# Loading the first four x tiles as half tiles on two queues, weight pieces 0 and 1 asked for first, and tokens 512 to 1023 of q, k, v in two halves of 256

**Profile.** How to read it: one execution, slowest core, us unless ns; L and a number is a source line. 1 busy time by engine, 2 the same in 40 slices (tenths; PEclk the granted TensorE clock), 3 DMA queues, 4 the chain that set the end, 5 groups by cost and what they waited for, 6 DMA issues and landing times.

```text
span 1151.7 us, 14458 instructions; the slowest of 8 cores (1148.6 to 1151.7 us)
## 1 busy us (share of the span) xinstructions
PE 1130.6 (98%) x5320; PEld 515.8 (45%) x5426; DVE 641.7 (56%) x605; ACT 268.1 (23%) x293; POOL 86.4 (8%) x171
## 2 busy tenths in 40 slices
PE   7899999999999999999999999999999999999998
PEld 3444444444444444444444444444444444444444
DVE  5741211466646673766467457656673655455566
ACT  3543333311131112112211221122112211111111
POOL 1010000000000000000000000000000000000000
PEclk9999999999999999999999999999999999999999
DMA  9573222253343343333333334333332225443512
GB/s 232 137 165 74 38 37 36 41 83 70 55 76 62 56 76 63 68 61 73 55 55 72 57 58 81 55 74 64 56 73 37 37 37 119 101 81 80 106 46 109
DMA packets 37012, 85.17 MB, mean 74 GB/s; under 512 B 5584, under 2 KB 5968, under 8 KB 36944
## 3 DMA queue, kind: packets, MB, share of 16 engines
q0 software_dynamic: 23040, 41.95, 25.2%
q1 hardware_dynamic: 13904, 42.30, 13.0%
HBM read 117.52 MB, written 8.65 MB: 110 GB/s over the span
## 4 chain that ended last, share of the span: by engine, by line
PE 97%; DMA 2%; issue 1%; DVE 0%; ACT 0%; SPq 0%; DVEq 0%; ACTq 0%; POOLq 0%
PE slot L347 80%; PE slot L304 14%; DMA ring<-w 1%; PE slot L362 1%; DMA xt<-x 1%; PE aux L314 1%; PE aux L296 1%; DVE abuf L596 0%; ACT xnb L411 0%; SPq L238 0%; DVE bn L483 0%; ACT qk L420 0%; DVE bn L484 0%; DVE abuf L600 0%; DVE mv L486 0%
## 5 line engine op out<-in xcount | busy, mean ns | idle before, releaser
L347 PE MATMUL slot<-xnT,ring 128*128 128x512 bf16 x4013 | 880.8, 379 | 4.4
L347 PEld LDWEIGHTS slot<-xnT,ring 128*128 128x128 bf16 x4096 | 400.7, 98 | 483.5 <-issue 0.4
L441 ACT ACTIVATE Cb<-slot,bt 128x1024 bf16<-128x1024 f32 x112 | 124.8, 1114 | 661.7 <-PE slot L347 661.7
L545 DVE SCALAR_TENSOR_TENSOR mask<-slot,bt,Mx 128x1024 uint16<-128x1024 f32 x112 | 143.7, 1283 | 165.7 <-PE slot L347 165.7
L558 DVE COPY_PREDICATED Fg<-mask,Cb 128x1024 bf16<-128x1024 uint16 x112 | 137.4, 1226 | 161.5 <-ACT Cb L441 161.5
L304 PE MATMUL slot<-xnT,ring 128*128 128x512 bf16 x750 | 169.9, 384 | 4.6 <-DMA ring<-w 3.3
L659 POOL DMA_DIRECT2D ring<-w x160 | 84.9, 531 | 1005.7 <-PE slot L347 811.8
L548 DVE SCALAR_TENSOR_TENSOR Mx<-slot,bt,Mx 128x1024 f32<-128x1024 f32 x112 | 143.8, 1284 | 12.8 <-DVE mask L545 1.4
L304 PEld LDWEIGHTS slot<-xnT,ring 128*128 128x128 bf16 x768 | 74.8, 99 | 95.1 <-issue 10.7
L506 DVE TENSOR_TENSOR prod<-qk 128x2048 bf16<-128x2048 bf16 x32 | 37.1, 1220 | 104.9 <-ACT qk L420 99.6
L420 ACT ACTIVATE qk<-slot,bt 128x512 bf16<-128x512 f32 x64 | 43.7, 685 | 62.0 <-PE slot L304 61.9
(11 more groups left out here) (42 smaller groups left out, 146.8 us busy)
## 6 DMA issues: line engine op xcount, KB each, us to landing
ring<-w POOLq DMA_DIRECT2D x160, 256.0 KB, 3.9
abuf<-awgt SPq DMA_DIRECT2D x64, 256.0 KB, 4.4
xt<-x SPq DMA_DIRECT2D x16, 512.0 KB, 10.6
xre<-xf SPq DMA_DIRECT2D x16, 512.0 KB, 8.2
out<-abuf SPq DMA_DIRECT2D x13, 512.0 KB, 4.7
out<-abuf SPq DMA_DIRECT2D x5, 256.0 KB, 2.0
awgt<-Aw SPq DMA_DIRECT2D x8, 32.0 KB, 1.9
out<-abuf SPq DMA_DIRECT2D x2, 128.0 KB, 1.9
```

What stands on the lines that cost most here:

```text
L347: mm = e.matmul(ps[:, q * 512:(q + 1) * 512], weight(i)[:, k, :], rows[:, k, tok:tok + 512], start=(k == 0), stop=(k == KC - 1))
L441: e.activation(dst, slot("c", h)[:], AF.Identity, bias=bt[:, col:col + 1]).then_inc(c_out, 1)
L545: e.scalar_tensor_tensor(out=mask[:, n % 2, :], in0=ps[:], scalar=bt[:, col:col + 1], in1=Mx[:, half, :], op0=ALU.add, op1=ALU.is_gt).then ...
```

**Timings so far.**

| what | value |
|---|---|
| time, median of 3 runs | 1153.77 us (1152.14 to 1154.37) |
| time of the profiled execution | 1153.37 us |
| its span, slowest of 8 cores | 1151.7 us (cores 1148.6 to 1151.7) |
| PE busy | 1130.6 us, 98% |
| DVE, ACT, POOL busy | 56%, 23%, 8% |
| mean DMA rate over the span | 74 GB/s |

**Computes.**

```python
xn = _layernorm(x, axis=-1)                        # x: (4, 4096, 1024) f32
q, k, v = split(xn @ Wqkv.T + bqkv)                # 16 heads of 64
s = softmax(q k / 8 over the 4 sequences) v @ Wproj.T + bproj
logits = (xn @ sel_w.T + sel_b).reshape(b, s, 1024, 8)
comp = xn @ comp_w[n].T + comp_b[n]                # 8 components
g = silu(the component whose logit is largest)
out = x + s * g
```

**Change tried.** Tiles 0 to 3 are each loaded as two halves of 64 rows, one from SyncE's queue and one from ScalarE's. Pieces 0 and 1 are asked for without a wait, the next six behind tiles 1, 2, 2, 5, 8, 8 (before: pieces 0 to 7 behind tiles 1, 2, 3, 4, 5, 6, 9, 11). The loads of tiles 7, 8 and 12 wait also for pieces 1, 4 and 5. For the first six pieces the tokens 512 to 1023 are worked in two blocks of 256, so there are 102 units and evictions and not 96, and the tables of transposes and scalings are laid out anew. Four of the 28 warm-up matmuls go.

```diff
+LOADED_BEHIND = {7: 1, 8: 4, 12: 5}
+ASKED_BEHIND = (None, None, 1, 2, 2, 5, 8, 8)
+BLOCKS = [(0, 512), (512, 256), (768, 256), (1024, 512), (1536, 512)]
...
-TURNED = {(0, 2): (4, 5), (0, 3): (6,), (0, 4): (7,), (1, 0): (8,), (1, 1): (9,), (1, 3): (10,), (1, 4): (11,),
-          (2, 0): (12,), (2, 1): (13,), (2, 3): (14,), (2, 4): (15,)}
-SCALED = {(0, 1): (4, 5), (0, 2): (6,), (0, 3): (7,), (0, 4): (8,), (0, 5): (9,), (1, 1): (10,), (1, 2): (11,),
-          (1, 4): (12,), (1, 5): (13,), (2, 1): (14,), (2, 2): (15,)}
...
+TURNED = {(0, 3): (4,), (0, 4): (5,), (1, 0): (6,), (1, 3): (7,), (1, 5): (8,), (2, 1): (9,), (2, 3): (10,), (2,
+          5): (11,), (3, 0): (12,), (3, 2): (13,), (3, 3): (14,), (3, 4): (15,)}
+SCALED = {(0, 2): (4,), (0, 4): (5,), (0, 5): (6,), (1, 0): (7,), (1, 2): (8,), (1, 3): (9,), (1, 5): (10,), (2,
+          1): (11,), (2, 2): (12,), (2, 3): (13,), (2, 5): (14,), (3, 0): (15,)}
...
     def sync_program(e):
...
-            e.dma_start(out=xt[:, t % NXT, :], in_=x_h[nn, rows, :]).then_inc(x_in[t % NXT], 16)
+            if t in LOADED_BEHIND:
+                e.wait_ge(w_in[LOADED_BEHIND[t]], 16)
+            if t < NSPLIT:
+                load_half(e, t, 0)
+            else:
+                e.dma_start(out=xt[:, t % NXT, :], in_=x_h[nn, rows, :]).then_inc(x_in[t % NXT], 16)
...
+    def load_half(e, t, half):
+        nn, rows = rows_of(t)
+        e.dma_start(out=xt[half * 64:half * 64 + 64, t, :],
+                    in_=x_h[nn, rows.start + half * 64:rows.start + half * 64 + 64, :]).then_inc(x_in[t], 16)
...
-                mm = e.matmul(qkv_bank(u), weight(i)[:, k, :], xnT[:, k, tb * 512:(tb + 1) * 512],
+                mm = e.matmul(qkv_bank(u)[:, 0:n], weight(i)[:, k, :], xnT[:, k, at:at + n],
...
-        warm_up(28)
+        warm_up(24)
...
+        for t in range(NSPLIT):
+            load_half(e, t, 1)
         e.wait_ge(const_ok, 6)
         e.activation(std[:, NT:NT + 1], eps_t[:], AF.Sqrt)
...
             if i < NRING:
-                t = (1, 2, 3, 4, 5, 6, 9, 11)[i]
-                e.wait_ge(x_in[t % NXT], 16 * (t // NXT + 1))
+                if ASKED_BEHIND[i] is not None:
+                    x_wait(e, ASKED_BEHIND[i])
```

More of the change, by code:

```diff
@@ L25 @@
 NXT = 7
+NSPLIT = 4
 NRING = 8
-NQKV = 96
+NQKV = 102
 NH = 128
@@ L89, in gate_at, with blocks_of, qkv_unit, last_unit @@
     return g // 16, g % 16
-def qkv_unit(c, comp, tb):
-    if c < 2:
-        return tb * 6 + c * 3 + comp
-    return 24 + (c - 2) * 12 + comp * 4 + tb
-TURNED = {(0, 2): (4, 5), (0, 3): (6,), (0, 4): (7,), (1, 0): (8,), (1, 1): (9,), (1, 3): (10,), (1, 4): (11,),
-          (2, 0): (12,), (2, 1): (13,), (2, 3): (14,), (2, 4): (15,)}
-SCALED = {(0, 1): (4, 5), (0, 2): (6,), (0, 3): (7,), (0, 4): (8,), (0, 5): (9,), (1, 1): (10,), (1, 2): (11,),
-          (1, 4): (12,), (1, 5): (13,), (2, 1): (14,), (2, 2): (15,)}
[L104 to L111, removed]
+LOADED_BEHIND = {7: 1, 8: 4, 12: 5}
+ASKED_BEHIND = (None, None, 1, 2, 2, 5, 8, 8)
+BLOCKS = [(0, 512), (512, 256), (768, 256), (1024, 512), (1536, 512)]
+WHOLE = [(0, 512), (512, 512), (1024, 512), (1536, 512)]
+def blocks_of(c):
+    return BLOCKS if c < 2 else WHOLE
+def qkv_unit(c, comp, b):
+    if c < 2:
+        return b * 6 + c * 3 + comp
+    return len(BLOCKS) * 6 + (c - 2) * 12 + comp * 4 + b
+def last_unit(c, comp):
+    return qkv_unit(c, comp, len(blocks_of(c)) - 1)
+TURNED = {(0, 3): (4,), (0, 4): (5,), (1, 0): (6,), (1, 3): (7,), (1, 5): (8,), (2, 1): (9,), (2, 3): (10,), (2,
+          5): (11,), (3, 0): (12,), (3, 2): (13,), (3, 3): (14,), (3, 4): (15,)}
+SCALED = {(0, 2): (4,), (0, 4): (5,), (0, 5): (6,), (1, 0): (7,), (1, 2): (8,), (1, 3): (9,), (1, 5): (10,), (2,
+          1): (11,), (2, 2): (12,), (2, 3): (13,), (2, 5): (14,), (3, 0): (15,)}
+def turned_behind(b, i):
+    return TURNED.get((b, i), ())
+def scaled_ahead(b, i):
+    return SCALED.get((b, i), ())
 def build_program():
@@ L231, in rows_of, with x_wait @@
         return t // 4, slice((t % 4) * 128, (t % 4) * 128 + 128)
+    def x_wait(e, t):
+        e.wait_ge(x_in[t % NXT], 16 * (t // NXT + 1) + (16 if t % NXT < NSPLIT else 0))
     def sync_program(e):
@@ L297, in tile_transposes, with qkv_matmuls @@
             tr.then_inc(tr_pe, 1)
-        def qkv_matmuls(c, comp, tb):
-            u, i = qkv_unit(c, comp, tb), c * 3 + comp
+        def qkv_matmuls(c, comp, b):
+            u, i = qkv_unit(c, comp, b), c * 3 + comp
+            at, n = blocks_of(c)[b]
             if u >= 6:
@@ L371, in tensor_program @@
             warm_up((5, 5, 1, 3)[t])
-        for tb in range(4):
-            e.wait_ge(tr_out, 4 * tb + 4)
+        for b, (at, n) in enumerate(BLOCKS):
+            e.wait_ge(tr_out, (at + n) // 128)
             for i in range(6):
-                if tb == 0:
+                if b == 0:
                     weight_wait(i)
-                qkv_matmuls(i // 3, i % 3, tb)
-                for t in turned_behind(tb, i):
+                qkv_matmuls(i // 3, i % 3, b)
+                for t in turned_behind(b, i):
                     tile_transposes(t)
@@ L412, in normalize, with qkv_evict @@
                          bias=nmr[:, t:t + 1]).then_inc(xn_ok, 1)
-        def qkv_evict(c, comp, tb):
-            u = qkv_unit(c, comp, tb)
+        def qkv_evict(c, comp, b):
+            u = qkv_unit(c, comp, b)
+            at, n = blocks_of(c)[b]
             e.wait_ge(qkv_pe, u + 1)
@@ L418, in qkv_evict @@
                 e.wait_ge(prod_ok, (c - 2) * 4)
-            dst = vT[:, c, tb * 512:(tb + 1) * 512] if comp == 2 else qk[:, c % 3, comp, tb * 512:(tb + 1) * 512]
-            e.activation(dst, qkv_bank(u), AF.Identity, bias=bt[:, c * 3 + comp:c * 3 + comp + 1]).then_inc(qkv_out, 1)
+            dst = vT[:, c, at:at + n] if comp == 2 else qk[:, c % 3, comp, at:at + n]
+            e.activation(dst, qkv_bank(u)[:, 0:n], AF.Identity, bias=bt[:, c * 3 + comp:c * 3 + comp + 1]).then_inc(qkv_out, 1)
         def ffn_evict(h):
@@ L458, in scalar_program @@
         e.wait_ge(bt_in, 16)
-        for tb in range(4):
+        for b in range(len(BLOCKS)):
             for i in range(6):
-                for t in scaled_ahead(tb, i):
+                for t in scaled_ahead(b, i):
                     normalize(t)
@@ L464, in scalar_program @@
                         square_root(t + 2)
-                qkv_evict(i // 3, i % 3, tb)
+                qkv_evict(i // 3, i % 3, b)
         for c in range(2, NC):
@@ L479, in statistics @@
             b = bn6[:, t % 2, :]
-            e.wait_ge(x_in[t % NXT], 16 * (t // NXT + 1))
+            x_wait(e, t)
             if t >= 2:
@@ L501, in products @@
             c, n = j // 4, j % 4
-            e.wait_ge(qkv_out, qkv_unit(c, 1, 3) + 1)
+            e.wait_ge(qkv_out, last_unit(c, 1) + 1)
             if j >= 4:
@@ L654, in gpsimd_program @@
                 if j < 24:
-                    e.wait_ge(qkv_pe, qkv_unit(j // 3, j % 3, 3) + 1)
+                    e.wait_ge(qkv_pe, last_unit(j // 3, j % 3) + 1)
                 else:
```

**Predicted.** The prediction took TensorE to bound the kernel, busy 98% of the span, with loads setting the pace before 42 us. It summed 7.7 - 1 - 0.9 - 2 = 3.8 us won, so 1149.9 us, range 1146.3 to 1154.0 us.

**Effect.** About level: a run takes 0.23% less time than it did.

| | before | after |
|---|---|---|
| time, median of 18 runs each | 1153.68 us | 1150.78 us |
| ratio, with its 95% interval | | 0.9977 (0.9970 to 0.9984) |
| spans of the 8 cores, profiled execution | 1148.6 to 1151.7 us | 1147.0 to 1148.5 us |

The kernel became 2.9 us faster, clear of the noise by the interval of the ratio. The forecast was 3.8 us, with the time inside the stated range. A median here takes in all runs, of which a few were in a slower state; a ratio takes in fast runs alone.

A forecast was written before the change was run, and what follows sets the result against it.

The forecast's parts named there:

- That TensorE's stops ahead of 42 us are on the path to the end: From 17.5 to 42 us loads set the pace; gains there should reach the end, everything behind being TensorE's own work.
- That the waits for the second piece and for a scaled tile go, and the clock with them, worth up to 7.7 us: Behind the first unit: waits of 1.99 and 2.91 us should mostly go, with 2.8 us of lowered clock.
- That tile 3 lands 2 to 3 us late and the first unit starts 1 us late: Ahead of the first unit: two pieces share the load path, fourth tile 2 to 3 us later, unit about 1 us.
- That forty-eight more matmuls cost 0.9 us: In the 256-column blocks: two matmuls take 0.238 us, one of 512 columns 0.22 us, so 0.9 us cost.
- That new waits take 2 us, on pieces 3 to 5 or on ScalarE's six more evictions: Allowance of 2 us for new TensorE waits, on weight pieces 3 to 5 or on ScalarE with six more evictions.
- the prediction's second suspect: ScalarE, with six more evictions, named as one possible place of the 2 us kept for new waits.
- That pieces 3 to 5 may come late: Late pieces as possible new waits; also in the slower case, 7 us lost against 5 won, chance of slower 0.16.
- its prize: Most that could be won ahead of 42 us: 4.9 us of waits and 2.8 us of lowered clock, some 7.7 us.
- its start and matmuls: Two costs: the first unit starting about 1 us later, and forty-eight more matmuls at 0.9 us.

**Why the prediction was right, and where its sum was not.**

The main cause of the 2.9 us: two kinds of stops of TensorE in the first 50 us, for weight pieces and for one scaled tile, and the half clock that followed such stops in six of eight cores, were traded for shorter waits at full clock. From the first unit of q, k, v to the turn (the transposes) of the last tile, tile 15, the kernel took 38.9 us instead of 42.2, as a mean of the cores. It needed two parts at once: pieces asked for early, and the second 512 tokens in halves of 256 with tables to match. With the new loads alone the kernel took 1153.95 us against 1153.54 before (ratio 1.0003, no gain), with the new blocks and tables alone 1154.94 (ratio 1.0014, slower). With the new loads and blocks of 512 under a table laid out for late tiles it took 1156.04 us against 1153.40; a better table for blocks of 512 was not looked for, so that the halves themselves are needed is likely and not shown.

*That TensorE's stops ahead of 42 us are on the path to the end.* Right. The stretch from the first unit to the turn of the last tile became 3.3 us shorter, the first unit came 0.6 us later, and the time fell by 2.9.

*That the waits for the second piece and for a scaled tile go, and the clock with them, worth up to 7.7 us.* Right in what went. No core of the kernel after waits for a piece, the longest single wait behind the first unit is 1.3 us where it was 2.4 to 2.9, and the granted clock from 19 to 50 us is 1.00 in all cores, where it was 0.89 to 0.94 in six. But 7.7 us is the sum of the slowest core, and the prediction treated the two waits as separate prizes. The loads are one path that was full in both kernels (249 and 247 GB/s from 17.5 to 42 us): a piece that comes earlier makes a tile later. With the loads alone the waits for pieces turned into 5.6 us of waits for tiles 4 to 7 in the slowest core; with the blocks alone the waits for pieces grew to 6.6 us. With the halves the second block can start on tiles 4 and 5, while tiles 6 and 7 are still behind the pieces: tile 7 is turned at 35.4 us, and the first 512 tokens are done at about 31.4.

*That tile 3 lands 2 to 3 us late and the first unit starts 1 us late.* The first unit came 0.6 us later, so this was somewhat too much. The statistics of tile 3 began 1.4 us later; when it landed is not shown, since before the change, and in seven of eight cores after it, VectorE was still busy with tile 2. The half tiles on two queues did not help: with whole tiles on one queue the kernel took 1150.84 us.

*That forty-eight more matmuls cost 0.9 us.* Too much: 24 matmuls of 256 columns step in 2.69 us (32.72 to 35.41), 0.112 us each, where one of 512 steps in 0.216 (32 of them from 19.39 to 26.29), so two cost 0.008 us more and 48 pairs 0.4 us.

*That new waits take 2 us, on pieces 3 to 5 or on ScalarE's six more evictions.* This is the step that was mis-sized. They were 3.1 us as a mean of the cores and 3.5 in the slowest, and none was for a piece. They are of two kinds. One, 1.05 to 1.27 us in every core, stands ahead of the third 512 tokens and comes from the new table: tile 11 is turned right behind the last unit of the block before, so TensorE has no other work while VectorE copies the tile out. In the kernel before tile 11 was turned one unit earlier, and no core waited there. The others, about 2 us, are for scaled tiles: in the slowest core 0.60 us for tile 5 and 0.34 to 0.57 for each of tiles 8 to 11. Tiles 8 to 11 come round a ring: VectorE's copy and statistics, ScalarE's square root, evictions and scaling in program order, TensorE's transposes. While the halves give TensorE 1.8 us of matmuls and 0.45 us of transposes per tile, the ring delivers one in 2.9 (tiles 8 to 11 were turned within 8.6 us). With half of the statistics left out VectorE had 0.5 us less to do per tile, tiles 8 to 11 came within 7.9 us, and the kernel took 1149.99 us, 0.8 us less, with intervals that overlap; so the statistics are a part of the ring, but not all of it. How much the evictions and the order on ScalarE give was not tried apart, so the prediction's second suspect, the six more evictions, stays open.

*That pieces 3 to 5 may come late.* They do not, because tiles 7, 8 and 12 are held behind pieces: without the hold each core waited 0.5 to 1.3 us for piece 5, and the kernel took 1151.67 us.

Taken together, as means of the cores: the waits behind the first unit were 5.4 us before, and the lowered clock cost about 1.6 (an estimate: a mean granted clock of 0.95 over the 31 us from 19 to 50), 7.0 together; less 0.6 for the later start, 0.4 for the matmuls and 3.1 of new waits, that is 2.9 us, as measured. The forecast's 3.8 came near in part by luck: its prize was 0.7 us too large and its new waits 1.1 us too cheap, but its start and matmuls, 0.9 us too dear, hid half of that.

**What to carry to other kernels.**

When two kinds of data share a load path that is full, as weight pieces and x tiles did here, asking for one earlier may only move the wait to the other, unless the work is cut so that it needs less of the other first; try such parts together, since each alone may show nothing or a loss. Before an interleaved stage is cut finer, compare the consumer's work per item (2.25 us here) with the time in which the engines that prepare it in program order deliver one (2.9 us), and leave a unit of other work between the turn of a tile and the unit that needs it (without one TensorE stood 1.05 to 1.27 us here). And a full load path calls for holding back what is needed late, not only for asking early for what is needed first.

**What the runs showed of the hardware.**

How long a single wait was did not settle whether the clock fell behind it. From 19 to 50 us the granted clock fell in six of eight cores of the kernel before, in six with the new loads alone, in all eight with the new loads and blocks of 512 under the table for late tiles (longest waits of 1.9 to 4.5 us), in one with the new blocks and tables alone, although its slowest core waited 6.6 us for pieces in five parts, in two with tiles 0 to 3 whole, where the fall came ahead of or in the first unit, and in none of the kernel after (longest wait 1.3 us). So long waits in one piece went with most of the falls. But in the kernel before, the wait for one scaled tile, of 2.4 to 2.9 us, was followed by a fall in five cores and left the clock full in three (2.59, 2.79 and 2.86 us); and without the hold of tiles 7, 8 and 12 the clock fell in one core behind waits of 0.60 and 1.19 us and stayed full in another behind 1.32. In the slowest core before, the weight loads of one matmul after another then started 0.43 us apart (23.91, 24.34 and 24.77 us), against a step of 0.216 us at full clock: the lower level is half, 1.2 of 2.4 GHz. The Trainium skill, page "TensorE: Matmul & The Clock Gate", section "What's actually happening", has these two levels and says that the gate's activity window runs free of the kernel; the trace agrees as far as it goes, since the same wait was followed by a fall in some cores and not in others.

A second queue did not bring the first tiles in sooner. With whole tiles on one queue the statistics of tile 3 began at 12.87 us, as a mean of the eight cores, in seven of them behind a wait for the load. With tiles 0 to 3 in halves on two queues and the same weight pieces beside them they began at 13.33 us, and at 13.40 with the new loads alone, there in six cores behind a wait for the load.
